# Eight-core AdaLN kernel: half of the weight preparation behind the first main GEMM, modulation in 48 steps, other order of the last four GEMMs

## The diff under test

The second weight GEMM (passes 8 to 15) and the weight preparation that depends on it move from before the first main GEMM (1, 0) to the place between it and (2, 0), where the seven modulation steps stood. The first weight product stays in XC and the second is evicted over it ("in place"), so that YB is free for the main chain; the statistics of the first two layer norms go into SQ, not SS. Modulation goes in 48 steps of one tile each, through three buffers and not two, a step behind one block at a time: 20 in passes 2 to 6, 7 in (1, 0), 23 (with two that only finish) in passes 8 to 13. The last four GEMMs become (1, 7), (2, 7), (3, 6), (3, 7), with the residual of chunk 7 in XA; LATE holds (1, 7) in place of (2, 7). The last quarter of the output is read back, added on VectorE and stored tile by tile, where it was one accumulating DMA.

```diff
 
 SEQ = [(1, 0), (2, 0)]
-for _k in range(1, NCH):
+for _k in range(1, NCH - 1):
     SEQ += [(1, _k), (3, _k - 1), (2, _k)]
-SEQ += [(3, NCH - 1)]
+SEQ += [(1, NCH - 1), (2, NCH - 1), (3, NCH - 2), (3, NCH - 1)]
 NG = len(SEQ)
 
...
+MOD_P = {}
+MOD_O = {}
+for _p in range(2, 7):
+    for _m in range(4):
+        MOD_P[_p, _m] = len(MOD_P)
+for _o, _m in ((0, 1), (0, 2), (0, 3), (1, 0), (1, 1), (1, 2), (1, 3)):
+    MOD_O[_o, _m] = len(MOD_P) + len(MOD_O)
+for _p, _m in [(8, 1), (8, 2), (8, 3)] + [(_p, _m) for _p in range(9, 14) for _m in range(4)]:
+    MOD_P[_p, _m] = len(MOD_P) + len(MOD_O)
+
+MOD_LAST_P = {4: (6, 7), 6: (14, 15), 10: (32, 33), 12: (40, 41), 14: (48, 49)}
+MOD_LAST_O = {0: (18, 19), 2: (26, 25)}
 
 
...
+              TT[:].rearrange("p a (b c) -> p (a b) c", c=128)]
...
+        def x2_of(k):
+
+            return XA if k == NCH - 1 else XC
+
...
+        def mr_of(l):
+
+            if l < 2:
+                return SQ[:, 1]
+            return SS[:].rearrange("p a b c -> p (a b) c")
 
...
-            def mod_step(g):
-
-                pc, pr = md_bank(min(g, 23))
-                if g >= 1:
-                    te.wait_ge(s_mdr, g)
-                    te.wait_ge(s_mde, g - 1)
-                    for h in range(2):
-                        mm = te.matmul(pc[:, 2 * h:2 * h + 2], MRW[:, h, :], sel[:],
-                                       start=True, stop=True)
-                    mm.then_inc(s_mds, 1)
-                if g == 24:
-                    return
-                te.wait_ge(s_mu[0], 16 * (g + 1))
-                te.wait_ge(s_mu[1], 16 * (g + 1))
-                for h in range(2):
+            def mod_step(u):
+
+                ps = md_bank(u)
+                if u >= 2:
+                    te.wait_ge(s_mdr, u - 1)
+                    if u >= 4:
+                        te.wait_ge(s_mde, u - 3)
+                    te.matmul(ps[:, 128:130], MRW[:, u % 2, :], sel[:],
+                              start=True, stop=True).then_inc(s_mds, 1)
+                if u < 48:
+                    te.wait_ge(s_mu[u % 3], 16 * (u // 3 + 1))
                     for kk in range(8):
                         r = 32 * (kk // 2)
-                        mm = te.matmul(pr[r:r + 32, 128 * h:128 * h + 128], silc[:, kk, :],
-                                       WU[h][:, kk, :], start=(kk % 2 == 0), stop=(kk % 2 == 1))
-                mm.then_inc(s_md, 1)
+                        mm = te.matmul(ps[r:r + 32, 0:128], silc[:, kk, :], WU[u % 3][:, kk, :],
+                                       start=(kk % 2 == 0), stop=(kk % 2 == 1))
+                    mm.then_inc(s_md, 1)
+
+            def mod_out(u):
+
+                if u < 48:
+                    te.wait_ge(s_mdr, u + 1)
+                te.wait_ge(s_mde, u - 1)
+
+            def plain(p):
+                te.wait_ge(s_wlo, SW[p] + 1)
+                te.wait_ge(s_olo, SO[p] + 1)
+                bank = Z if p % 4 < 2 else W
+                for m in range(4):
+                    if p == 8:
+                        te.wait_ge(s_c21, m + 1)
+                    elif p == 10:
+                        te.wait_ge(s_ev, ev_cnt(0, EV11, m))
+                    elif p in (4, 6):
+                        te.wait_ge(s_gev, 2 * p - 8 + m + 1)
+                    elif p in (12, 14):
+                        te.wait_ge(s_gev, 2 * p - 8 + m + 1)
+                    if m >= 2 and p in MOD_LAST_P:
+                        mod_out(MOD_LAST_P[p][m - 2])
+                    block(bank[m], W_SLOT[SW[p]], O_SLOT[SO[p]], m, p % 2 == 0)
+                    if (p, m) in MOD_P:
+                        if p < 8:
+                            te.wait_ge(s_gev, 4 * (p // 2))
+                        elif p < 10:
+                            te.wait_ge(s_ev, ev_cnt(0, EV11, 3))
+                        else:
+                            te.wait_ge(s_gev, 20 + 4 * (p // 2 - 5))
+                        mod_step(MOD_P[p, m])
 
             def stats(l, ps):
                 te.wait_ge(s_su, 4 * chunk_of(l) + 4)
...
                 if n == 0:
-                    te.wait_ge(s_c21, 4)
-                    for g in MOD_GAP:
-                        mod_step(g)
-                if t == 2 and n in LATE:
-                    te.wait_ge(s_ev, ev_cnt(n, EV11, 3))
-                    stats(LN_LAST, W[3])
+                    for p in range(8, 16):
+                        plain(p)
...
+            def fin_last():
+
+                ve.wait_ge(s_xr, 16 * (NCH + 1))
+                pl = G3_PLACE[3]
+                for m in range(4):
+                    ve.wait_ge(s_tanh, 3 * NCH - 1 + m + 1)
+                    ve.scalar_tensor_tensor(XA[:, pl, m], XA[:, pl, m], MOD[:, 40 + m, 0:1],
+                                            XR[:, m], ALU.mult, ALU.add).then_inc(s_fin, 1)
 
...
                 if n == 0:
+
+                    o_lo(4)
+                    w_lo(5)
+                    scan(0, 0)
+                    o_lo(5)
+                    w_lo(6)
+                    evict(0, EV11)
+                    o_lo(6)
+                    scan(0, 1)
+                    scan(0, 2)
+                    w_lo(7)
+                    scan(0, 3)
+                    w_lo(8)
+                    prep_lo(2, 0)
+                    o_lo(7)
+                    variance(1)
+                    traw(1, 0)
+                    lo(1, 0)
+                    rstd(1)
+                    w_lo(9)
+                    prep_lo(2, 1)
+                    prep_lo(2, 2)
+                    traw(1, 1)
+                    lo(1, 1)
+                    ve.wait_ge(s_mde, 48)
+                    plus_one(4)
+                    clamp(5)
+                elif late:
                     scan(n, 1)
                     scan(n, 2)
...
+                elif late:
                     scan(n, 1)
                     scan(n, 2)
                     evict(n, EV11)
                     scan(n, 3)
-                if n == 1:
-                    ve.wait_ge(s_mde, 24)
-                    plus_one(4)
-                    clamp(5)
-                if late and t == 2:
-                    evict(n, EV11)
-                    add(n)
-                    sums(LN_LAST, 1)
-                    sums(LN_LAST, 2)
-                    sums(LN_LAST, 3)
-                    variance(LN_LAST)
-                    rstd(LN_LAST)
-                    for i in range(4):
-                        apply(LN_LAST, i)
-                if late:
                     lo(n + 1, 0)
...
+            def tanh_last():
+                pl = G3_PLACE[3]
+                for m in range(4):
+                    sc.wait_ge(s_ev, ev_cnt(NG - 1, EV11, m))
+                    sc.activation(XA[:, pl, m], XA[:, pl, m], AF.Tanh).then_inc(s_tanh, 1)
```

More of the change, by code:

```diff
@@ L26 @@
 SEQ = [(1, 0), (2, 0)]
[L27 removed]
+for _k in range(1, NCH - 1):
     SEQ += [(1, _k), (3, _k - 1), (2, _k)]
[L29 removed]
+SEQ += [(1, NCH - 1), (2, NCH - 1), (3, NCH - 2), (3, NCH - 1)]
 NG = len(SEQ)
[L32 removed]
+LATE = (0, NG - 4)
 SW = [0, 1, 2, 3, 3, 2, 1, 4, 5, 6, 7, 8, 8, 7, 6, 9]
 SO = [0, 1, 1, 0, 2, 3, 3, 2, 4, 5, 5, 4, 6, 7, 7, 6]
[L37 to L40, removed]
+R_SLOT = [0, 1, 2, 0, 1, 2, 1, 0, 2, 1]
+W_SLOT = [0, 1, 2, 0, 2, 1, 2, 0, 1, 0]
+O_SLOT = [0, 1, 2, 1, 1, 2, 0, 2]
+W_AFTER = {3: 0, 4: 5, 8: 8, 9: 13}
+W_AFTER_MAIN = {5: 4, 6: 5, 7: 6}
+O_AFTER = {3: 2, 7: 10}
+O_AFTER_MAIN = {4: 4, 5: 5, 6: 6}
+RING_HI = {0: 3, 1: 6, 2: 7, 7: 11, 8: 14, 9: 15}
+RING_W = {0: 4, 1: 6, 2: 7, 7: 12, 8: 14, 9: 15}
 W_QUAD = [0, 2, 3, 1, 0]
@@ L51 @@
 G3_PLACE = [1, 3, 0, 2]
+LN_LAST = 2 * NCH - 1
 def ln_early(n):
-    t, k = SEQ[n]
-    if t == 1 and k >= 1:
-        return 2 * k
+    if n > 1 and SEQ[n - 1][0] == 2:
+        k = SEQ[n - 1][1]
+        return LN_LAST if k == NCH - 1 else 2 * k + 2
     return 1 if n == 1 else None
@@ L151, in build_program @@
         s_yq = [sem(f"s_yq{i}") for i in range(4)]
-        s_mu = [sem("s_mu0"), sem("s_mu1")]
+        s_mu = [sem(f"s_mu{i}") for i in range(3)]
         s_md = sem("s_md")
@@ L207, in ln_src @@
         def ln_src(l):
-            return XA if (l == 0 or (l % 2 == 1 and l != LN_LAST)) else XC
+            return XA if of_x(l) else x2_of(chunk_of(l))
         def of_x(l):
-            return ln_src(l) is XA
+            return l == 0 or (l % 2 == 1 and l != LN_LAST)
         def chunk_of(l):
@@ L243, in res_scale, with md_bank @@
             return 1.0, vecs[:, 4, ct:ct + 1]
[L245 to L249, removed]
+        MD_SET = {}
+        for (p_, m_), u_ in MOD_P.items():
+            MD_SET[u_] = W if p_ % 4 < 2 else Z
+        for (o_, m_), u_ in MOD_O.items():
+            MD_SET[u_] = W
+        def md_bank(u):
+            return MD_SET[u][2 + u % 2]
+        def mr_of(l):
+            if l < 2:
+                return SQ[:, 1]
+            return SS[:].rearrange("p a b c -> p (a b) c")
         def x2_ready(eng, k, i):
@@ L360, in sync_program @@
                 for o in range(7):
```

(253 more changed lines are left out.)

291 lines of the change are left out of this document (133 added, 158 removed).

## The program it belongs to

```python
mod = (silu(c) @ wmod).reshape(16, 6, 1, 1024)
sa, ca, ga, sb, cb, gb = (mod[:, i] for i in range(6))
ga = (2*(ga >= 0) - 1) * maximum(abs(ga), 0.25)      # gb likewise
h = layernorm(x) * (1 + ca) + sa
# scan over time: state = sigmoid(a) * state + b * h_t
x = x + ga * (scan(h @ w_in.T + b_in) @ w_out.T + b_out)
h = layernorm(x) * (1 + cb) + sb
x = x + gb * tanh(h @ weight @ aux1 @ aux2 + bias)
```

## Baseline

| what | us |
|---|---|
| time, median | 2225.36 |
| time, lowest | 2222.97 |
| profiled execution, its own time | 2214.5 |
| its span (slowest core) | 2213.0 |
| TensorE matmul busy in it | 1975.7 (89%) |
| VectorE busy | 1521.0 (69%) |
| ScalarE busy | 1221.6 (55%) |

### One profiled run, no edit

One profiled execution on the slowest core, in us unless ns is written; L12 is line 12 of the kernel. 1 busy time (PEld: TensorE's weight loads), 2 busy tenths in 40 slices (PEclk: granted clock), 3 DMA queues, 4 the chain that ended last, 5 costly groups with the idle time before them and its releaser, 6 DMA issues.

```text
span 2213.0 us, 27240 instructions; the slowest of 8 cores (2208.8 to 2213.0 us)
## 1 busy us (share of the span) xinstructions
PE 1975.7 (89%) x9769; PEld 918.4 (42%) x9952; DVE 1521.0 (69%) x1123; ACT 1221.6 (55%) x1423; POOL 94.1 (4%) x140
## 2 busy tenths in 40 slices
PE   6776886499999999999999999999999999999175
PEld 2333443344444444444444444444444444444032
DVE  4424556268976897779777977796779677963651
ACT  4344543255576557655765576557656765554243
POOL 0000000100000000000000000000000000000000
PEclk9888997599999999999999999999999999999588
DMA  9784378356658765876587658665876587348414
GB/s 307 265 276 161 134 266 266 114 165 197 228 163 206 222 230 162 207 219 234 165 212 209 241 160 214 205 244 159 211 212 239 161 206 219 120 133 193 150 57 95
DMA packets 63715, 433.02 MB, mean 196 GB/s; under 512 B 7616, under 2 KB 7872, under 8 KB 14048
## 3 DMA queue, kind: packets, MB, share of 16 engines
q1 hardware_dynamic: 45792, 330.47, 43.9%
q0 software_dynamic: 17792, 100.80, 20.0%
HBM read 341.99 MB, written 89.26 MB: 195 GB/s over the span
## 4 chain that ended last, share of the span: by engine, by line
PE 79%; DMA 8%; DVE 5%; issue 3%; ACT 3%; SPq 0%; POOL 0%; ACTq 0%; DVEq 0%; POOLq 0%
PE z L469 15%; PE z L472 15%; PE z L467 14%; PE w L469 12%; PE w L472 11%; PE w L467 11%; DMA ws_d<-SS 3%; DMA XR<-wmod 3%; DMA SV<-a1t 1%; DMA ws_d<-SQ 1%; PE z L493 1%; DVE SQ L721 1%; ACT SQ L1127 1%; DVE OR L640 1%; PE w L503 0%
## 5 line engine op out<-in xcount | busy, mean ns | idle before, releaser
L469 PE MATMUL z<-OR,WR 128*128 128x512 bf16 x1662 | 636.1, 383 | 61.0 <-DVE OR L640 55.8
L467 PE MATMUL z<-OR,WR 128*128 128x512 bf16 x1592 | 608.4, 382 | 21.5 <-DVE OR L606 21.4
L469 PE MATMUL w<-OR,WR 128*128 128x512 bf16 x1278 | 488.6, 382 | 9.8 <-DVE WR L600 5.6
L467 PE MATMUL w<-OR,WR 128*128 128x512 bf16 x1225 | 467.8, 382 | 8.6 <-ACT MOD L1009 8.5
L472 PE MATMUL z<-OR,WR 128*128 128x512 bf16 x1634 | 425.8, 381 | 1.6
L472 PE MATMUL w<-OR,WR 128*128 128x512 bf16 x1258 | 327.2, 381 | 1.2
L467 PEld LDWEIGHTS z<-OR,WR 128*128 128x128 bf16 x1664 | 164.1, 99 | 279.0 <-issue 87.7
L640 DVE TENSOR_TENSOR OR<-YB,OR 128x2048 bf16<-128x2048 f32 x48 | 109.9, 2290 | 204.4 <-ACT OR L1049 204.4
L469 PEld LDWEIGHTS z<-OR,WR 128*128 128x128 bf16 x1664 | 164.0, 99 | 198.0 <-issue 6.3
L472 PEld LDWEIGHTS z<-OR,WR 128*128 128x128 bf16 x1664 | 163.6, 98 | 198.8 <-issue 4.4
L467 PEld LDWEIGHTS w<-OR,WR 128*128 128x128 bf16 x1280 | 125.9, 98 | 169.4 <-issue 21.9
(11 more groups left out here) (127 smaller groups left out, 2033.1 us busy)
## 6 DMA issues: line engine op xcount, KB each, us to landing
WR<-ws_d SPq DMA_DIRECT2D x168, 1024.0 KB, 6.8
SQ<-xt SPq DMA_DIRECT2D x32, 1024.0 KB, 8.1
XA<-x SPq DMA_DIRECT2D x32, 1024.0 KB, 15.7
out<-XC SPq DMA_DIRECT2D x32, 1024.0 KB, 12.4
out<-XC POOLq DMA_DIRECT2D x32, 1024.0 KB, 14.0
XR<-wmod POOLq DMA_DIRECT2D x48, 512.0 KB, 5.6
XC<-x POOLq DMA_DIRECT2D x24, 1024.0 KB, 11.1
SS<-mr_d POOLq DMA_DIRECT2D x16, 1024.0 KB, 7.3
```

What stands on the lines that cost most here:

```text
L467: te.matmul(ps[:], WR[:, wslot, 0, kk, c], OR[:, oslot, 0, kk, :], start=(first and kk == 0), stop=False, skip_group_check=True)
L469: te.matmul(ps[:], WR[:, wslot, 0, kk, c], OR[:, oslot, 1, kk, :], start=False, stop=False, skip_group_check=True)
```

## Expected

TensorE was taken as never idle for long from about 500 to 2055 us, so gains lay at the ends: 58 - 24 + 8 = 42 us at the end plus 38 at the start, 2225 - 80 = 2145 us, range 2105 to 2185.

## Measured

The edit saved 4.5% of the run time.

| | before | after |
|---|---|---|
| lowest time, us | 2222.97 | 2122.18 |
| median time, us | 2224.2 | 2265.72 |
| ratio | | 0.9548 (95% interval 0.9520 to 0.9576) |
| profiled execution, its own time | 2214.5 | 2124.45 |
| its span | 2213.0 | 2122.5 |

By the ratio the time after is 2224.2 x 0.9548 = 2124 us, and the kernel is 4.5% faster. The work of the engines is the same within 4 us; only idle time went.

A forecast was written before the change was run, and what follows sets the result against it.

The forecast's parts named there:

- The old gap at the end, 58 us, goes, and a new one of 24 us comes: Around the last layer norm: idle 17.7 and 40.7 us go, and 24 us come between (1, 7) and (2, 7).
- 8 us behind the last matmul: After the last matmul: the 23 us there lose about 8, as the last quarter avoids one scaled block and accumulating store.
- 38 us at the start: Before (2, 0): tiles are fetched under matmuls, so (2, 0) starts near 390 us instead of 427, counted as 38 us.
- The middle is left alone: From about 500 to 2055 us: TensorE is never idle for long and the change leaves that stretch alone.
- Every step stalls TensorE for ScalarE's evictions, some 2.5 us each, 120 us in all: Strongest way to slower: 48 modulation steps each stall TensorE some 2.5 us, 120 us, giving 2265 us; slower had 0.02.
- The sum: Whole kernel: 42 us at the end plus 38 at the start make 80 us, from 2225 to 2145 us.

## Afterwards

### Why the prediction was right, and what it missed

The main cause of the measured outcome is that two places where TensorE stood idle were filled with TensorE's own work. At the end, the last layer norm now runs under a GEMM that doesn't need it: with the old order of the last four GEMMs put back alone, TensorE's waits there rose from 22.3 to 57.3 us and the lowest time from 2116.1 to 2150.5 us. At the start, the modulation steps run between blocks of the second weight GEMM: with 23 of them put back into one stretch, that stretch took 58 us at a granted clock of 0.54, where the steps cost 19 us inside the passes, and the time rose by 40 to 52 us, depending on which measurement of the changed kernel it is held against. The second main GEMM (2, 0) then started at 424 to 434 us on the eight cores, and before the change at 423 to 429, so moving the weight GEMM with these steps in one stretch gains nothing at the start.

- **The old gap at the end, 58 us, goes, and a new one of 24 us comes.** Right. The new gap, between the first two GEMMs of the last chunk, (1, 7) and (2, 7), is 22.3 us. It could be worked out from rows because VectorE executes in order: applies, four scans, eviction and low half, less the two products of blocks under which part of it hides. The sum left out one step, the high half on ScalarE before the low half, for which VectorE waits 2.1 us in the gap.
- **8 us behind the last matmul.** Right in kind, too small: 23.4 us became 11.5. Tanh in four pieces with a fused multiply-add, and plain stores of 256 KB, save 12 us together; with the old last quarter put back the stretch was 23.2 us.
- **38 us at the start.** 34 us on the slowest core and 40 by the median of the eight, but that the term came out near is partly luck, because its steps missed in opposite ways. The first main GEMM, (1, 0), was to start at 185 us and starts at 198.6 (191.8 at the earliest of the cores); it was to take 85 us and took 90 (86 to 91 on the eight cores); and the eight passes with their steps were to take 118 us and take 104. A part of the first miss is a DMA of 1 MB, the broadcast of the first layer norm's statistics: it took 17.3 to 22.8 us on the eight cores with 4 MB of w_out loaded beside it, and 8.0 to 13.6 us with w_out held back until it was done, when (1, 0) started 9 us earlier in the mean, at 183.0 to 188.6 us. The Trainium skill says, in DMA: Bandwidth & Descriptors, Issuing engines are not separate DMA queues, that transfers issued by the sync and GpSimd engines run on the same 16 DMA engines and interleave; these two runs agree, as the broadcast is issued by GpSimd and w_out by SyncE. The last miss is that stalls of TensorE were expected in the passes, and there are hardly any: TensorE is busy for 100 of 104 us there.
- **The middle is left alone.** Wrong, and this is the step of the prediction that failed. The change moved one square on ScalarE ahead of three copies, and that square was on the path to the statistics matmul in every cycle: six waits of 1.8 us, 11 us, are gone. With all four copies put back ahead of the square, seven such waits (12.3 us) returned and the lowest time rose by 14.4 us. The row stood in the trace of before, as a wait of TensorE for VectorE's sums of 10.6 us in six equal pieces; the prediction took TensorE's waits from both ends only.
- **Every step stalls TensorE for ScalarE's evictions, some 2.5 us each, 120 us in all.** As a whole this way to slower did not come, and no row gave the 2.5 us. In the eight passes behind (1, 0) a step costs 19 / 23 = 0.8 us in all. But in the plain passes before (1, 0), with 20 steps, it came in part: TensorE waits for ScalarE there for 33 us, in five waits of 1.9 to 10.5 us. Over the eight cores these waits are 29 to 34 us, where the plain passes of before held 17 to 26.
- **The sum.** 80 us were predicted and 2145 us; the ratio gives about 2124 us, 100 us less than before. Of the 20 us between, 11 are the square, 4 the last stores and 4 the gaps at the end (60.3 us around the norm, with its statistics, became 22.3), with 4 us less at the start and 3.5 us given back in the middle on the slowest core. The other 9 are for the most part the choice of the core: the spans of the slowest core in the two profiled executions differ by 90.5 us, and the medians of the eight cores by 98. The executions of before that were not traced took about 10 us longer than its profiled one (2224.2 us the median, 2214.5 the profiled); no trace shows where they lose it. On the medians of the cores, the parts put back one at a time cost 35 us (order of the last GEMMs), 12 us (square) and 42 us (start of (2, 0) with the steps in one stretch), and the stretch behind the last matmul 12 us: 101 us in all, near the 98 and 100 us that were gained.

### What to carry to other kernels

Before work is said to be "off the part that changes", list the waits of the bottleneck engine over the whole span and look for equal small waits that repeat per cycle: one reordered instruction on another engine was worth 11 to 14 us here. An idle gap can be filled with the bottleneck engine's own independent work in pieces of the size of a load: the same 23 steps cost 58 us alone and 19 us between blocks. When a serial tail is moved, the new gap can be added up from the in-order queue of the engine that will be last, with the short waits in which it hands over to another engine and back.

### What was not expected of the hardware

TensorE restarted at the lower of its two clock levels after both idle stretches at the end, and the shorter stretch paid no less. Windows of the changed kernel behind its 22.3 us gap (the granted clock is the third number from the end):

```profile
1893.00:1895.00 2.00, 2.00 (x6) 0.69 (x5) 0.21 (x1) 1.70 (x1) 0.00 (x0) 0.55 0.00 0
1895.00:1897.00 2.00, 2.00 (x11) 0.88 (x9) 1.69 (x1) 2.00 (x3) 0.00 (x0) 1.00 0.00 0
```

The granted clock is 0.50, the lower level of 1.2 GHz, for nine tenths of the first of these windows, as its mean is 0.55, so until about 1894.8 us, 5.8 us after the first matmul (1888.97), and then 1.00, which is 2.4 GHz. Before, behind a gap of 40.7 us, the first matmul starts at 2115.52 us, and the window that holds the rise is

```profile
2117.00:2119.00 2.00, 2.00 (x7) 0.69 (x5) 1.91 (x1) 0.00 (x0) 0.00 (x0) 0.55 0.00 0
```

so the clock rose at about 2118.8 us, 3.3 us after it. On the eight cores the lower level lasted 3.4 to 5.8 us behind the gap of 22 us, and 3.0 to 4.0 us behind the gap of 40 us. The Trainium skill says, in TensorE: Matmul & The Clock Gate, What's actually happening, that the array's clock is at 1.2 GHz when idle and at 2.4 GHz when busy; both restarts agree, with the rise some us after the matmuls began.
